# Softmax attention: order of the GpSimd stacking and value copies, engine of the key copy, place of the first group's scores

**Profile.** How to read it: one execution, slowest core, us unless ns; L and a number is a source line. 1 busy time by engine, 2 the same in 40 slices (tenths; PEclk the granted TensorE clock), 3 DMA queues, 4 the chain that set the end, 5 groups by cost and what they waited for, 6 DMA issues and landing times. The chain is left out here.

```text
span 2129.7 us, 31850 instructions
## 1 busy us (share of the span) xinstructions
PE 1931.3 (91%) x10704; PEld 1415.8 (66%) x10704; DVE 1303.5 (61%) x3066; ACT 846.8 (40%) x1363; POOL 312.1 (15%) x417
## 2 busy tenths in 40 slices
PE   5999999999879999999987888888888899999998
PEld 3666666666567788888754555555555777888887
DVE  4666666566577555555586666666654765555554
ACT  2333333333255434333313454445444554443342
POOL 1222222122000010001062111111110001000100
PEclk9999999999999999999997999999999999999999
DMA  9400000000124422311011111111110154223111
GB/s 335 120 1 1 1 1 0 0 1 1 57 61 116 112 81 62 96 46 52 14 52 28 32 30 31 27 30 31 30 31 10 53 127 104 86 57 97 51 44 54
DMA packets 66067, 115.02 MB, mean 54 GB/s; under 512 B 14250, under 2 KB 30762, under 8 KB 65580
## 3 DMA queue, kind: packets, MB, share of 16 engines
q1 hardware_dynamic: 65964, 113.66, 19.1%
HBM read 82.76 MB, written 24.04 MB: 50 GB/s over the span
## 5 line engine op out<-in xcount | busy, mean ns | idle before, releaser
L2163 DVE CUSTOM_DVE_ANT_0 b_ps_scores<-b_ps_scores,b_mask_wide 128x384 f32<-128x384 f32 (+3 forms) x512 | 247.0, 509 | 166.8 <-PE b_ps_scores L1899 164.8
L2295 ACT ACTIVATE b_exp<-b_ps_by_keys 128x512 f32<-128x512 f32 (+1 forms) x352 | 190.6, 561 | 238.3 <-PE b_ps_by_keys L1932 238.1
L1899 PE MATMUL b_ps_scores<-b_k_stack,b_q_stack_one 128*128 128x384 f32 (+3 forms) x512 | 188.8, 410 | 6.8 <-DMA b_q_stack_one<-b_q_stack 4.8
L1634 POOL CAST f_low_rank_stack<-f_soft_stack 64x1024 fp32r<-64x1024 f32 x64 | 71.6, 1118 | 800.4 <-PE f_ps_up L1116 661.6
L536 POOL TENSOR_TENSOR a_roped<-a_roped,a_rope_sin 128x512 f32<-128x512 f32 x80 | 123.8, 1547 | 413.3 <-DVE a_rope_sin L435 413.3
L1503 ACT ACTIVATE f_hidden_high<-f_gated 128x512 fp32r<-128x512 f32 (+1 forms) x120 | 75.8, 632 | 245.4 <-DVE f_gated L1291 122.8
L307 PE MATMUL a_ps_proj<-xT,a_w_qkv 128*128 128x512 f32 x320 | 153.3, 603 | 4.7 <-DVE a_rope_sin L435 4.6
L1503 ACT ACTIVATE f_low_rank_stack<-xT 64x1024 fp32r<-64x1024 f32 x128 | 135.0, 1055 | 54.2 <-DVE xT L1331 52.6
L1930 PE MATMUL b_ps_by_keys<-b_q_stack_neg,b_k_stack_one 128*128 128x256 f32 (+3 forms) x512 | 154.9, 354 | 0.5 <-ACT b_q_stack_neg L2272 0.3
L1297 DVE TENSOR_TENSOR f_hidden_low<-f_gated,f_hidden_high 128x512 fp32r<-128x512 f32 (+1 forms) x120 | 82.7, 690 | 109.1 <-ACT f_hidden_high L1503 108.6
L1899 PEld LDWEIGHTS b_ps_scores<-b_k_stack,b_q_stack_one 128*128 128x128 f32 x512 | 97.4, 206 | 74.8 <-DVE b_neg_max L2163 39.4
(11 more groups left out here) (278 smaller groups left out, 4694.5 us busy)
## 6 DMA issues: line engine op xcount, KB each, us to landing
f_scalar_rows<-scalars SPq DMA_DIRECT2D x64, 256.0 KB
soft_rows<-f_softT SPq DMA_DIRECT2D x8, 1024.0 KB, 7.1
f_soft_rows<-soft_rows SPq DMA_DIRECT2D x32, 256.0 KB, 3.2
b_k_stack_one<-b_k_stack SPq DMA_DIRECT2D x128, 64.0 KB, 2.0
f_scalar_rows<-scalars SPq DMA_DIRECT2D x64, 96.0 KB, 2.5
b_q_stack_one<-b_q_stack SPq DMA_DIRECT2D x128, 48.0 KB
w_copy<-in_w1p SPq DMA_DIRECT2D x1, 4800.0 KB, 26.7
e_first_layer<-in_w SPq DMA_DIRECT2D x1, 3840.0 KB, 38.5
```

The lines of the kernel that those rows point to most:

```text
L1899: nc.tensor.matmul(s_ps[u % NSB][:, 0:N], qz[:, par, h, qi * P:(qi + 1) * P], ks[:, par, 0:N], start=True, stop=True).then_inc(scored, 1)
L2163: nc.vector.tensor_tensor_reduce(bank, bank, mask_s[:, S - (qi + 1) * P:S], -1.0, 3e38, ALU.add, ALU.min, nmax[:, qi, h:h + 1]).then_inc(m ...
L2295: nc.scalar.activation(ex[:, kj % 2, h0:h0 + nh, 0:N], p_ps[u % NPB][:, 0:nh * N].rearrange("p (h n) -> p h n", h=nh), ACT.Exp)\
```

**Timings so far.**

| what | before |
|---|---|
| time, median of 3 runs | 2138.31 us (2135.35 to 2139.41) |
| the profiled execution's own time | 2131.46 us |
| its span in the trace | 2129.7 us |
| TensorE (PE) busy over the span | 1931.3 us, 91% |
| VectorE (DVE) busy | 1303.5 us, 61% |
| ScalarE (ACT) busy | 846.8 us, 40% |
| GpSimd (POOL) busy | 312.1 us, 15% |
| score matmul, line 1899, mean of 512 | 410 ns |
| maximum of a score bank, line 2163, mean of 512 | 509 ns |
| slots of the softmax attention | about 1147 to 1617 us |

**Task.**

```python
def _L0_attn_b_ref(hidden_states, Wq, bq, Wk, bk, Wv, bv, Wo, bo):
    ...
    q = split_heads(hidden_states @ Wq.T + bq)
    k = split_heads(hidden_states @ Wk.T + bk)
    v = split_heads(hidden_states @ Wv.T + bv)
    ...  # rotary embedding of q and k, twice
    scores = jnp.einsum('bhqd,bhkd->bhqk', q, k) / math.sqrt(dh)
    causal = jnp.tril(jnp.ones((T, T), dtype=bool))
    scores = jnp.where(causal[None, None], scores, -jnp.inf)
    weights = jax.nn.softmax(scores, axis=-1)
    out = jnp.einsum('bhqk,bhkd->bhqd', weights, v)
    out = out.transpose(0, 2, 1, 3).reshape(B, T, H * dh)
    return out @ Wo.T + bo
...
x = x + _L0_attn_b_ref(_layernorm(x, axis=-1), ...)
```

**Patch.** GpSimd now places the values of group G-1 behind the split of group G, and runs the split of group 1 between the rotations; its addition of the output bias to x moves out of the projections into the first slots. `read_k` moves from VectorE (step 14) to ScalarE (step 11). The stacks and scores of group 0, its maxima and the stacks of group 1 stand between the projections of tiles 6 to 14; for this the projections use two banks for q and k and one for v where they had three and three, the scratch of the rotation has four turns in place of two, and the constants are made before the rotations instead of behind them.

```diff
-    STACK_AT, READ_Q_AT, READ_K_AT = [3, 11], 4, 14
+    STACK_AT, READ_Q_AT, READ_K_AT = [3, 11], 4, 11
...
-    STACK_FIRST = [4, 11]
+    FIRST_AT = {6: (0, 0), 7: (0, 1), 8: (1, 0), 9: (1, 1)}
+    FIRST_SCORES = {9: [0], 10: [1, 2, 3], 11: [4, 5, 6], 12: [7, 8, 9], 13: [10, 11, 12], 14: [13, 14, 15]}
+    RING = 4
...
@@ TensorE
-                if n >= NPB:
-                    pe.wait_ge(rope_a, n - NPB + 1)
+                if n >= 2:
+                    pe.wait_ge(rope_a, n - 1)
...
-                if n >= 2 * NSB and n % 2 == 0:
-                    pe.wait_ge(v_read, n // 2 - NSB + 1)
-                bank = s_ps[n // 2 % NSB][:, (n % 2) * D:(n % 2 + 1) * D]
+                if n >= 2 and n % 2 == 0:
+                    pe.wait_ge(v_read, n // 2)
+                bank = p_ps[2][:, (n % 2) * D:(n % 2 + 1) * D]
...
-            transpose_x(0)
+            transpose_x(0, 0)
+            transpose_x(0, 1)
             for n in range(NT):
                 qkv(n // BT, n % BT)
-                if n % BT == 1 and n // BT + 1 < NB:
-                    transpose_x(n // BT + 1)
-            pe.wait_ge(xT_done, NB)
+                if n % BT in (1, 2) and n // BT + 1 < NB:
+                    transpose_x(n // BT + 1, n % BT - 1)
+                if n == 6:
+                    pe.wait_ge(consts, 4)
+                if n in FIRST_AT:
+                    G, s = FIRST_AT[n]
+                    stack(G, G, s)
+                for u in FIRST_SCORES.get(n, []):
+                    score(0, 0, u)
+            neg(0, 0)
             pe.wait_ge(rope_a, NT)
             pe.wait_ge(v_read, NT // 2)
-            pe.wait_ge(consts, 4)
-            stack(0, 0, 0)
-            stack(0, 0, 1)
-            for u in range(NU):
-                score(0, 0, u)
-                if u in STACK_FIRST:
-                    stack(1, 1, STACK_FIRST.index(u))
-            neg(0, 0)
-            pe.wait_ge(k_stacked, 2)
             slots(pe, slot)
...
@@ GpSimd
             for n in range(NT):
...
-                nc.gpsimd.tensor_tensor(dst, t1[:, n % 2, :, :], t2[:, n % 2, :, :], ALU.add).then_inc(rope_done, 1)
-                if i == BT - 1:
-                    pool.wait_ge(normalised, b + 1)
-                    apart(pool, c)
-                    xs = c.x[:, b * BT:(b + 1) * BT, :]
-                    nc.gpsimd.tensor_tensor(xs, xs, bias_o[:, :].unsqueeze(1).to_broadcast([P, BT, D]), ALU.add)\
-                        .then_inc(biased_o, 1)
-            split(nc.gpsimd, pool, 1, 1)
+                nc.gpsimd.tensor_tensor(dst, t1[:, n % RING, :, :], t2[:, n % RING, :, :], ALU.add).then_inc(rope_done, 1)
+                if n == BT + 2:
+                    split(nc.gpsimd, pool, 1, 1)
             pool.wait_ge(v_read, NT // 2)
             place_v(0, 0)
-            place_v(1, 1)
-            with pool.Fori(0, NG // 2 - 1) as t:
+            for G in range(2, 4):
+                split(nc.gpsimd, pool, G, G % 2)
+                place_v(G - 1, 1 - G % 2)
+                bias_x(2 * G - 4)
+                bias_x(2 * G - 3)
+            with pool.Fori(0, NG // 2 - 2) as t:
                 for p in range(2):
-                    split(nc.gpsimd, pool, 2 * t + p + 2, p)
-                    place_v(2 * t + p + 2, p)
+                    split(nc.gpsimd, pool, 2 * t + p + 4, p)
+                    place_v(2 * t + p + 3, 1 - p)
+            place_v(NG - 1, 1)
...
@@ VectorE
-                    if u == READ_K_AT and not at(G, 0) and not at(G, NG - 1):
-                        read_k(G + 1, 1 - par)
...
-            for n in range(NT):
-                rope(n)
-                if n % BT == BT - 1 and n // BT + 2 < NB:
-                    ln_normalise(n // BT + 2)
             nc.vector.tensor_copy(maskb[:, :], maskf[:, 1, :]).then_inc(consts, 1)
...
-            dve.wait_ge(zeroed, 1)
             dve.wait_ge(consts, 4)
+            for n in range(NT):
+                rope(n)
+                if n == BT + 1:
+                    dve.wait_ge(zeroed, 1)
+                    dve.wait_ge(rope_done, BT)
+                    split(nc.vector, dve, 0, 0)
+                if n % BT == BT - 1 and n // BT + 2 < NB:
+                    ln_normalise(n // BT + 2)
+                for u in FIRST_SCORES.get(n, []):
+                    maximum(0, 0, u)
+            halves(0, 0)
             dve.wait_ge(rope_done, NT)
-            split(nc.vector, dve, 0, 0)
-            read_k(0, 0)
-            maxima(0, 0)
...
@@ ScalarE
+            def read_k(G, par):
+
+                act.wait_ge(stack_ps, 2 * G + 2)
+                if not (isinstance(G, int) and G < 2):
+                    act.wait_ge(k_placed[par], 32 * (G - par))
+                nc.scalar.activation(ks[:, par, :], t_ps[:, :], ACT.Copy).then_inc(k_stacked, 1)
...
+                    if u == READ_K_AT and not last and not at(G, NG - 2):
+                        read_k(G + 2, par)
```

More of the change, by code:

```diff
@@ L1715, in softmax_attention @@
         spare = ex[:, :, :, :].rearrange("p a h s -> p (a h s)")
-        t1, t2 = (spare[:, j * 4 * D:(j + 1) * 4 * D].rearrange("p (r s d) -> p r s d", r=2, s=2) for j in range(2))
+        t1, t2 = (spare[:, j * 2 * RING * D:(j + 1) * 2 * RING * D].rearrange("p (r s d) -> p r s d", r=RING, s=2)
+                  for j in range(2))
         oT = sb("out_features", [P, 2, KD, P])
@@ L1758, in at, with x_bank @@
             return isinstance(G, int) and G == n
[L1760 to L1766, removed]
+        def x_bank(b, k):
+            return (p_ps[2], s_ps[2])[k] if b == NB else (o_ps, t_ps)[k] if b == 0 else o_ps
         def y_bank(n):
@@ L1832, in _, with transpose_x @@
         def _(pe):
-            def transpose_x(b):
+            def transpose_x(b, k):
                 pe.wait_ge(normalised, b + 1)
-                if b > 0:
-                    pe.wait_ge(xT_done, b)
+                if 0 < b < NB:
+                    pe.wait_ge(xT_done, KD * b + k)
                 if b == NB:
                     pe.wait_ge(added, NT - BT)
[L1840 to L1843, removed]
+                for i in range(BT):
+                    last = nc.tensor.transpose(x_bank(b, k)[:, i * P:(i + 1) * P], c.xn[:, i, k * P:(k + 1) * P],
+                                               c.ident[:, :])
                 last.then_inc(xT_ps, 1)
@@ L1849, in qkv @@
                 if i == 0:
-                    pe.wait_ge(xT_done, b + 1)
+                    pe.wait_ge(xT_done, KD * (b + 1))
                 if n == 0:
@@ L1853, in qkv @@
                     pe.wait_ge(bias_set, 1)
-                if n >= NPB:
-                    pe.wait_ge(rope_a, n - NPB + 1)
+                if n >= 2:
+                    pe.wait_ge(rope_a, n - 1)
                 x = xT[b % 2]
                 for k in range(KD):
-                    nc.tensor.matmul(p_ps[n % NPB][:, :], x[:, k, i * P:(i + 1) * P], w[:, k, 0:2 * D],
+                    nc.tensor.matmul(p_ps[n % 2][:, :], x[:, k, i * P:(i + 1) * P], w[:, k, 0:2 * D],
                                      start=(k == 0), stop=False)
-                nc.tensor.matmul(p_ps[n % NPB][:, :], ones[:, :], bias_rows[:, 0:2 * D], start=False, stop=True)\
+                nc.tensor.matmul(p_ps[n % 2][:, :], ones[:, :], bias_rows[:, 0:2 * D], start=False, stop=True)\
                     .then_inc(qk_ps, 1)
-                if n >= 2 * NSB and n % 2 == 0:
-                    pe.wait_ge(v_read, n // 2 - NSB + 1)
-                bank = s_ps[n // 2 % NSB][:, (n % 2) * D:(n % 2 + 1) * D]
+                if n >= 2 and n % 2 == 0:
+                    pe.wait_ge(v_read, n // 2)
+                bank = p_ps[2][:, (n % 2) * D:(n % 2 + 1) * D]
                 for k in range(KD):
@@ L1870, in stack @@
             def stack(G, par, s):
-                bank = k_bank(G) if s == 1 else t_ps
                 if s == 0:
                     pe.wait_ge(stacked, G + 1)
[L1875 to L1878, removed]
+                if at(G, 1) and s == 0:
+                    pe.wait_ge(k_stacked, 1)
+                elif s == 0 and not at(G, 0):
                     pe.wait_ge(neg_done, G - 1)
-                elif not at(G, 2):
+                elif s == 1 and (at(G, 0) or at(G, 1) or at(G, 2)):
+                    pe.wait_ge(q_stacked, G + 1)
+                elif s == 1:
                     pe.wait_ge(normed, G - 2)
-                else:
-                    pe.wait_ge(q_stacked, G + 1)
                 for i in range(BT):
-                    last = nc.tensor.matmul(bank[:, i * P:(i + 1) * P].bitcast(F32R),
+                    last = nc.tensor.matmul(t_ps[:, i * P:(i + 1) * P].bitcast(F32R),
                                             stk[:, par, s, i, :, :, :].rearrange("p h a d -> p (h a d)"),
@@ L1904, in neg @@
                 pe.wait_ge(halved, G + 1)
-                if at(G, 0):
-                    pe.wait_ge(q_stacked, G + 2)
-                elif at(G, NG - 1):
+                if at(G, NG - 1):
                     pe.wait_ge(normed, G - 1)
@@ L2039, in _ @@
```

(62 more changed lines are left out.)

**Estimate beforehand.** TensorE was taken to set the pace in the slots, busy 406.25 of 470 us. Savings of 45.5 + 13 + 17 + 6 = 81 us led from 2138 to 2057 us, range 2036 to 2084.

**Outcome.** The changed kernel took 2034.35 us, the median of four runs (2032.6 to 2035.94), against 2138.86 us for the kernel before (2135.35 to 2143.4).

A forecast was written before the change was run, and what follows sets the result against it.

The forecast's parts named there:

- the stall: In the slots, TensorE's wait for GpSimd's split ahead of the stacking of the queries; all 45.5 us were to go.
- the wait for the row maxima: TensorE's 16.6 us wait for VectorE ahead of each slot's last transposes; moving the key copy was to save 13 us.
- the clock: TensorE's granted clock in the slots, 0.63 of full behind the long wait; all slots on the faster side, counted as 17 us.
- the first group: Between projections and slots, 21 us at half clock: about 18 go, 9 and some 3 come back, leaving 6 us saved.
- the two waits: TensorE's idle time in the slots: 45.5 us for GpSimd's split and 16.6 us for VectorE's maxima, nearly all of it.
- the cut: Slots at half of 1.78 us would give 27 us; counted as 17, since smaller waits would show.
- The stall on two banks: Rotations with two banks stall the projections at half clock for 15 us, part of the slower case, chance 0.03.
- the scores: 16 scores of 0.41 us, moved among the projections; with the transposes they were to add 9 us there.
- The strongest way to the other side: TensorE waits for VectorE's score ring and ScalarE's exponentials as for GpSimd, projections stall 15 us; near 2145 us, slower 0.03.

**Why the prediction was right in kind and too small in size.**

The main cause is the order on GpSimd. In the old order the split of a group into high and low parts stood behind a copy of the values that had to wait for a result of TensorE in the very slot that needed the split, and TensorE waited 1.57 us for it 29 times. With that order turned alone the kernel took 2066.95 against 2139.8 us: 72.9 us of the 104.5. With the old order put back in the changed kernel it took 2110.09 against 2034.35 us, some 12 us of it by two additions of a bias that then delayed the split. By the trace with the order turned alone, 45.5 us of the 73 are the stall and 28 us busy time of TensorE, most of it clock.

The prediction had the mechanism and added 45.5 us for the stall, 13 for the wait for the row maxima, 17 for the clock and 6 for the first group, 81 in all. The terms measured 45.5, 16.3, 28.7 and 14.9. What failed is the size of the clock term, 11.7 us short, and of the first group, 8.9 us short; the maxima add 3.3, and the three make up the 24 us by which the sum fell short.

- **That TensorE sets the pace of the slots and the two waits can go: right.** Its idle time over 31 slots fell from 63.8 us (469.90 less 406.15 busy) to 2.1 us (379.60 less 377.49).
- **The stall for GpSimd, 45.5 us: right**, to the tenth.
- **VectorE's row maxima, for which TensorE waited at the end of a slot, counted as 13 us: a little too small.** The wait was 16.6 us and 0.3 are left. I had kept some back for no reason that a row gave: VectorE's copy of the keys (0.69 us) stood straight ahead of the last maximum, and was longer than the wait of 0.55 us a slot.
- **The clock, counted as 17 us: the step that failed.** The prediction worked out 27 us from slots of 14.40 and 16.18 us and then cut it to 17, "since smaller waits will show once the large ones go". None showed. TensorE's busy time for the same 2797 matmul records fell from 406.15 to 377.49 us, 28.7 us, as the granted clock went from 0.94 to 1.00 of 2.4 GHz. The uncut 27 came near this, but in part by luck. Of the 1.78 us between a slow and a fast slot 0.3 was stall (1.75 against 1.43 us), already in the 45.5, and only 1.5 the clock; and of the 28.7 us some 5 are not the clock, since slots at clock 1.00 too kept TensorE busy 0.17 us longer than in the changed kernel (12.39 against 12.22 us), which leaves about 23 for it (estimates from the single slots). As for the cut, the rows spoke against it: VectorE was busy 295 and ScalarE 227 us in 31 slots, 9.5 and 7.3 us a slot, which leaves room in slots of 12.3 us.
- **The first group, whose transposes, scores and maxima moved in among the projections, counted as 6 us: too small by more than half.** The windows give 14.9 us, and a kernel with only the two changes of the slots took 18.7 us more than the changed one. The prediction took 18 us off and put 12 back. Between the last projection and the first transposes with maxima in them there were 22 us and there is 1, so 21 went. Put back were only 6.7 us: the projections took 51.7 us from their first matmul to their last (1072.9 to 1124.6) and take 58.3 (1076.6 to 1134.9).

These are TensorE's rows in the changed kernel, first where it waits for a bank of the rotation, then where the first scores stand between two projections, and last the end:

```profile
1087.43 1.98 PE L1856 MATMUL b_ps_by_keys<-b_w_qkv,xT 128*128 128x512 f32 x4 [2.02 <-DVE b_exp L2145]
...
1117.59 0.53 PE L1895 MATMUL b_ps_scores<-b_k_stack,b_q_stack_one 128*128 128x128 f32 x3
1117.95 1.93 PE L1856 MATMUL b_ps_by_keys<-b_w_qkv,xT 128*128 128x512 f32 x4
...
1134.44 0.47 PE L1866 MATMUL b_ps_by_keys<-b_bias_rows,b_ones 128*128 128x256 f32 x1
1135.95 0.54 PE L1906 MATMUL b_ps_transposed<-b_ident_f32r,b_stack_tokens 128*128 128x128 f32 x4 [1.05 <-DVE b_stack_tokens L2166]
```

and in the kernel before, from the last projection to the first scores:

```profile
1124.15 0.47 PE L1868 MATMUL b_ps_scores<-b_bias_rows,b_ones 128*128 128x256 f32 x1
1130.39 0.72 PE L1885 MATMUL b_ps_transposed<-b_ident_f32r,b_stack_tokens 128*128 128x128 f32 x4 [5.77 <-DVE b_stack_tokens L1788]
...
1136.42 0.91 PE L1899 MATMUL b_ps_scores<-b_k_stack,b_q_stack_one 128*128 128x128 f32 x3 [4.80 <-DMA b_q_stack_one<-b_q_stack]
```

The stall on two banks came, 2.02 us and once. It is not the banks' alone: VectorE makes the constants from 1084.61 to 1085.83 us, ahead of its first rotation, which frees the bank, so about 1.2 us of it are theirs. The term that was most mis-sized is the scores: I charged each of the 16 at 0.41 us, the mean duration of a score matmul in the kernel before. But three of them hold up the next projection by 1117.95 - 1117.59 = 0.36 us, 0.12 us each, since a matmul's duration reaches into the next one's; the longest three, of 512 columns, take 0.69 us. All 16 come to 2.6 us, not 6.6. The Trainium skill says under "Perfetto Trace Analysis", Identifying the Most-Contended Engine, that the busy share of matmuls is not a good measure of how close a kernel is to its peak, because matmuls are pipelined. This trace shows the pipelining, with 386 ns as the mean duration of a score matmul and 120 to 230 ns as its step. The parts of this move (the scores, the banks, the constants, the larger scratch) were not run apart, so their shares are read from one trace.

The strongest way to the other side, that TensorE would wait for VectorE to free its ring of score banks and for ScalarE's exponentials as long as it had for GpSimd and that the rotations with two banks would stall the projections for 15 us, did not come: in the changed kernel TensorE waits 0.3 us for VectorE and 0.5 us for ScalarE in all 31 slots, and the projections stalled once on their banks, for 2.02 us.

Together: 45.5 + 16.3 + 28.7 are 90.5 us for the slots, where the windows say 90.3, and 14.9 ahead of them make 105, against 104.5 by the medians.

**What to carry to other kernels.**

On an engine that works in program order, look not at how busy it is but at what each instruction waits for: GpSimd was busy 15% of the time, and yet the order of its work cost 73 us, because an instruction that waits for a late result stood ahead of one whose inputs had long been ready and which TensorE needed next. Price a stall of TensorE with the clock it costs: here 45.5 us of waits went with another 28 us of busy time, most of it matmuls at a lower clock, and when the rows give such a term, leave it whole unless a row shows what would take its place. Charge added matmuls by the step from one to the next, not by the duration of one.

**What the runs showed of the hardware.**

The granted clock answered to short stalls. Before, TensorE stood still 1.4 to 1.8 us for GpSimd and 0.55 us for VectorE in each slot of 14 to 16 us. In one slot the clock was 1.00 up to the stall, 0.63 (1304.5 to 1306.5 us) and 0.52 of full in the four us behind it, and 1.00 again (full is 2.4 GHz; 0.5 would be the lower level, 1.2 GHz). The windows of the stall and of the end of the dip (length, busy time of PE, PEld, DVE, ACT and POOL, granted clock, DMA share, GB/s):

```profile
1302.50:1304.50 2.00, 0.81 (x8) 0.71 (x8) 0.11 (x2) 0.48 (x1) 0.96 (x3) 1.00 0.00 0
...
1306.50:1308.50 2.00, 2.00 (x11) 1.11 (x14) 1.16 (x5) 0.90 (x2) 0.00 (x0) 0.52 0.21 49
1308.50:1310.50 2.00, 1.98 (x14) 0.79 (x6) 0.95 (x4) 0.37 (x1) 0.00 (x0) 1.00 0.20 49
```

Cut slot by slot, the traces show how often it fell. The first slot is left out, since it is below 1.00 in every kernel (0.75 to 0.87).

| kernel | stall for GpSimd | stall for VectorE | slots of 30 with the clock at 0.83 to 0.90 | clock over 31 slots |
|---|---|---|---|---|
| before | 1.4 to 1.8 us | 0.55 us | 14 | 0.94 |
| key copy moved | 1.4 to 1.7 us | none | 9 | 0.96 |
| changed kernel with GpSimd's old order | 1.4 to 1.7 us, twice 5.9 | none | 7 | 0.96 |
| GpSimd's order turned | none | 0.55 us | 0 | 0.99 |
| changed kernel | none | none | 0 | 1.00 |

With only the 0.55 us stall, TensorE's busy time was within 0.7 us of that without any (378.17 against 377.49 us). So the two waits do not add up in what they cost: apart they were worth 72.9 and 25.8 us, 98.7 in sum, and together 86.7. The length of a stall does not decide by itself. The stall for GpSimd was 1.41 to 1.44 us in one slot and 1.72 to 1.75 us in the next, and in the kernel before 13 of the 14 dips came with the longer one; but with the key copy moved a slot with 1.70 us kept 1.00 (1236.9 to 1251.0 us) and the next, with 1.41 us, fell to 0.89. What does decide was not taken apart here.

The Trainium skill describes under "TensorE: Matmul & The Clock Gate", A second HAM failure mode, another kernel in which frequent small idle times between groups of matmuls make the clock swing between its two levels. These traces agree: in the kernel before, from the fourth slot on, every second slot was 1.8 to 2.0 us longer.
